# Products with v in every second step, both key chunks of a pair of heads at once

## The chip, the cores and the metric

The kernel runs on one core of a Trainium2 chip. The metric is the device time of one launch in microseconds (us), the median of several runs. The engines of a core work through queues of their own, in order, and wait for each other at semaphores: TensorE (PE in the rows, with its weight loads as PEld), VectorE (DVE), ScalarE (ACT), GpSimd (POOL), and SyncE (SP), which only issues transfers here.

## The reference

A decoder layer on x of shape (2, 256, 128) in float32: a routed self-attention whose result is replaced by rows of the flipped x for the kept half, cross-attention with 16 heads of width 8 to a context of 512 rows, and a mixture of 8 experts, top 2, and a shared one. Each is followed by a residual and a layer norm. The part that the change touches is the cross-attention:

```
q = jnp.einsum('btd,hdk->bhtk', tgt, Wq) + bq
k = jnp.einsum('bsd,hdk->bhsk', src, Wk) + bk
v = jnp.einsum('bsd,hdk->bhsk', src, Wv) + bv
scores = jnp.einsum('bhtk,bhsk->bhts', q, k) * scale
weights = jax.nn.softmax(scores, axis=-1)
out = jnp.einsum('bhts,bhsk->bhtk', weights, v)
```

## The kernel before

**Order.** There is no scheduler. TensorE's order is written out by one loop over steps n = 0 to 57. Steps 0 to 39 are the cross-attention (FIRST_EXPERT is 40), the rest the expert layers. ScalarE and VectorE have loops of their own over the same numbers.

**What a step does on TensorE.** The 32 (batch, head) pairs are worked on in groups g of four heads, four steps to a group. In this order a step issues:

- `scores(n)`, n up to 31 (line 1024): two matmuls, queries by all 512 keys, into one of two double-banked rings. VectorE takes row maxima from it (line 875) and the ring is free again.
- `scores_t(u)` (line 1058): unit u is n - 7 from step 10 on (n - 6 before). It makes the transposed scores of two heads for two key chunks, as two *halves*, one head each, of two matmuls each. Each half goes to a bank of its own, out of three (`e_bank`) that are handed out in turn (`take_slot`). ScalarE takes the exponential of each half into `probs` (line 513), and that frees the bank. So a half can't start until the exponential of the half three slots earlier is done.
- side work through the same three banks: `max_rows(g)` (lines 1067 and 1070) in step 4g + 5, which ScalarE copies out to `q_max` (line 504), and projections of q in steps 10, 14 and 18.
- `p_v(w, cc)` (line 1082): probabilities by v, for the pair w of units 2w and 2w + 1 (four heads), key chunk cc of two. Four column tiles side by side, accumulated in `o_bank`. Each matmul shows as two in the trace, so one call has 8 rows. `probs` holds three pairs. The exponentials of unit 2w wait for `p_v(w - 3, 1)`.
- in steps 31, 32, 33, 35 and 37 one link of the chain that leads from attention to the experts for batch 0: outputs transposed (line 1102), rows transposed (1110), output projection (1119), x2 transposed (1128), router (1138). Between them VectorE and GpSimd work. In steps 36 to 39 the first expert matmuls (`up`, line 1156) are mixed in.

The scores of step n and the transposed ones of unit n - 7 use opposite pairs of TensorE's four row bands, so from step 10 on both run side by side.

The lines that hand out the banks:

```
kind = SLOTS[i - E_BANKS][0]
if kind in BY_ACT:
    pe.wait_ge(slot_act, taken_by_act(SLOTS[i - E_BANKS]))
```

Of the kernel before, what the change touches and what calls it, by code (L numbers as in the profile page):

```python
# [33 lines left out]
UNITS = B * H  # L34
# [10 lines left out]
def max_step(g):  # L45
    return 4 * g + 5


def unit_of(n):

    u = n - 6 if n < 9 else n - 7
    return u if 0 <= u < UNITS and n != 9 else None
# [33 lines left out]
def taken_by_act(item):  # L86

    return sum(before[0] in BY_ACT for before in SLOTS[:SLOT_OF[item] + 1])


def decoder_layer(nc, x_rows, x_flip, row_router, ctx_t, wq_bq, wk_bk, wv, wo_wr, bv_bo_br, w_gate, w_up, w_down, out):
    ctx = ExitStack()
    with ctx:
# [829 lines left out]
        def _(pe):  # L923
            def keep_busy(dst, count):

                for _ in range(count):
                    nc.tensor.matmul(dst[:, 0:P], all_one[:, 0:P], all_one[:, 0:P], start=True, stop=True)  # L927
# [33 lines left out]
            def spread_rows(b):  # L961
                if b == 0:
                    pe.wait_ge(ident_ready, 1)
                pe.wait_ge(rw_ready, b + 1)
                for t in range(TT):
                    last = nc.tensor.transpose(rank_bank[b][:, P * t:P * t + P], rw_wide[:, TT * b + t, :], ident[:, :])
                last.then_inc(rw_rows, 1)
# [35 lines left out]
            def scores(n):  # L1003
                dst = ring[n % 2]
                if n >= 2:
                    pe.wait_ge(maxima, n - 1)
                if n == 0:

                    pe.wait_ge(v_ready, 1)
                if n == 1:  # L1010
                    pe.wait_ge(k_lo_ready, 2)
                g, t, jp = n // 4, n // 2 % 2, n % 2
                b, s = divmod(g, SETS)
                if n % 4 == 0:
                    if g == 0:
                        pe.wait_ge(k_band_ready, 1)
                        pe.wait_ge(q_band_ready, 1)
                    elif b == 0:
                        pe.wait_ge(slot_act, max(taken_by_act(("k0", s)), taken_by_act(("q0", s))))
                    else:  # L1020
                        pe.wait_ge(slot_act, max(taken_by_act(("k1", s)), taken_by_act(("q1s", s // 2))))
                for jj in range(2):
                    band = slice(BAND * (2 * jp + jj), BAND * (2 * jp + jj) + BAND)
                    last = nc.tensor.matmul(dst[:, jj, :], q_band[band, b, s, P * t:P * t + P], k_band[band, b, s, :],  # L1024
                                            start=True, stop=True, tile_position=(band.start, 0))
                last.then_inc(scores_full, 1)
# [20 lines left out]
            def scores_t(u):  # L1047
                g, cp, jp = u // 4, u // 2 % 2, u % 2
                b, s = divmod(g, SETS)
                if u % 4 == 0:  # L1050
                    pe.wait_ge(slot_act, taken_by_act(("max", g)))
                for half in range(2):
                    dst = take_slot(("half", u, half))
                    j = 2 * jp + half
                    band = slice(BAND * j, BAND * j + BAND)
                    for cc in range(2):
                        c = 2 * cp + cc
                        last = nc.tensor.matmul(dst[:, T * cc:T * cc + T], k_band[band, b, s, P * c:P * c + P],  # L1058
                                                q_max[band, g % 2, :], start=True, stop=True, tile_position=(band.start, 0))
                    last.then_inc(slot_full, 1)  # L1060

            def max_rows(g):
                dst = take_slot(("max", g))
                b, s = divmod(g, SETS)
                if g == 0:
                    pe.wait_ge(ident_r_ready, 1)
                nc.tensor.matmul(dst[:, 0:T], ident_r[:, :], q_band[:, b, s, :], start=True, stop=False)  # L1067
                pe.wait_ge(parts_ready, g + 1)
                for t in range(TT):
                    last = nc.tensor.matmul(dst[:, P * t:P * t + P], max_wide[:, g % 2, t, :, :].rearrange("p j r -> p (j r)"),  # L1070
                                            ident_r[:, :], start=False, stop=(t == TT - 1))
                last.then_inc(slot_full, 1)

            def p_v(w, cc):

                g, cp = divmod(w, 2)
                b, s = divmod(g, SETS)
                pe.wait_ge(slot_act, taken_by_act(("half", 2 * w + 1, 1)))
                if w % 4 == 0 and w and cc == 0:
                    pe.wait_ge(o_moved, w // 4)  # L1080
                for j in range(4):
                    last = nc.tensor.matmul(o_bank[32 * j:32 * j + 32, 0:T], v_aug[:, b, 2 * cp + cc, 4 * I_OF[s] + j, :],  # L1082
                                            probs[:, w % 3, j, cc, :], start=(w % 4 == 0 and cc == 0),
                                            stop=(w % 4 == 3 and cc == 1), tile_position=(0, 32 * j))
                if cc == 1:
                    last.then_inc(pv_done, 1)
# [92 lines left out]
            def side(n, item):  # L1179
                kind, i = item  # L1180
                dst = take_slot(item)
                if kind in ("k0", "k1"):
                    if n > 3:
                        keep_busy(dst, 1)
                    last = k_select_into(dst[:, :], int(kind == "k1"), i)
                elif kind == "q0":
                    last = q_select_into(dst[:, 0:T], 0, i)
                elif kind == "q1s":
                    for s in (2 * i, 2 * i + 1):
                        last = q_select_into(dst[:, T * (s % 2):T * (s % 2) + T], 1, s)  # L1190
                elif kind == "x1T":
                    last = x1_transposed_into(dst, 1)
                elif kind == "q1":
                    last = q_proj_into(dst, 1)
                last.then_inc(slot_full, 1)

            chain = (outputs_transposed, rows_transposed, attn_out, x2_transposed, router)
            for n in range(STEPS):
                if n < STEPS_ATT:
                    scores(n)  # L1200
                if unit_of(n) is not None:
                    scores_t(unit_of(n))
                for item in SIDE.get(n, ()):
                    side(n, item)
                if n == 2:

                    pe.wait_ge(v_ready, 2)
                    spread_rows(1)
                for g in range(B * SETS):
                    if n == max_step(g):  # L1210
                        max_rows(g)
                if n in FILLED:
                    if n == FILLED[0]:

                        pe.wait_ge(rank_done, 2)
                    keep_busy(o_bank, 2)
                if n == FIRST_EXPERT - 1:
                    for part in EARLY_UP[n]:
                        up(*part)
                v = n - PV_LAG  # L1220
                if 0 <= v < UNITS and v % 2:
                    p_v(v // 2, 0)
                if 2 <= v <= UNITS and v % 2 == 0:
                    p_v(v // 2 - 1, 1)
                if n < FIRST_EXPERT:
                    for kind, at in zip(chain, CHAIN_AT[0]):
                        if n == at:
                            kind(0)
                if n in EARLY_UP and n < FIRST_EXPERT - 1:
                    for part in EARLY_UP[n]:  # L1230
                        up(*part)
                if n >= FIRST_EXPERT:
                    f = n - FIRST_EXPERT
                    if f + 2 < B * FFNS:
                        up("gate", f + 2)
                        up("up", f + 2)
                    down(f)
                    for kind, at in zip(chain, CHAIN_AT[1]):
                        if n == at:
                            kind(1)  # L1240
# [39 lines left out]
```

## Time and profile before

| what | value |
|---|---|
| median of 3 runs | 122.27 us (121.88 to 122.44) |
| the profiled execution | 122.03 us, of which the span of the trace is 120.3 us |
| TensorE busy | 112.2 us, 93% of the span |
| VectorE, ScalarE, GpSimd busy | 91.8, 73.6, 51.3 us |

The span runs from the first instruction to the last. Start-up and first steps take it up to about 28 us, steps 10 to 31 to about 58 us, the chain to the experts to about 72 us, and the experts to about 112 us. A busy TensorE isn't a TensorE at its peak, as matmuls are pipelined and their ends are modelled. So starts of instructions, not their ends, tell its pace.

### The profile page before, as it was taken

The page shows a single profiled execution, that of the slowest core. Times are in us where ns is not written, and L with a number is a line of the kernel's source. Part 1 is how long each engine was busy: PE and PEld are TensorE (multiplying, and loading weights), DVE is VectorE, ACT ScalarE, POOL GpSimd, SP SyncE. Part 2 cuts the span into 40 slices and gives each one's busy share as a digit, 9 for nine tenths or more (in the row PEclk, how much of TensorE's full clock was granted, in tenths as well). Part 3 has the DMA queues.
Part 4 walks back from the last instruction along what each step waited for, and adds up shares of the span by engine and source line. Part 5 has one row for each costly group of instructions (what it writes and reads, how often), then busy time and mean ns, then how long its engine had stood idle before and what let it go on. Part 6 is the DMA issues. An engine that isn't in the chain of part 4 may idle for free.

```text
span 120.3 us, 2679 instructions
## 1 busy us (share of the span) xinstructions
PE 112.2 (93%) x976; PEld 85.4 (71%) x976; DVE 91.8 (76%) x194; ACT 73.6 (61%) x161; POOL 51.3 (43%) x105
## 2 busy tenths in 40 slices
PE   5998999899999999999997999999999999999920
PEld 5956756685555654655563577999999999999920
DVE  6499599987888788998825357975996799965672
ACT  0865786586988978988767573445465524645200
POOL 7852033489798948659302000222434204422211
PEclk9999999999999999999999999999999999999997
DMA  1846998000000000000000000000000000100001
GB/s 38 240 159 245 195 424 367 0 0 0 3 8 0 0 0 5 0 0 5 0 0 0 5 0 0 0 0 5 0 0 0 3 0 8 44 0 0 5 0 44
DMA packets 2877, 5.43 MB, mean 45 GB/s; under 512 B 432, under 2 KB 2224, under 8 KB 2480
## 3 DMA queue, kind: packets, MB, share of 16 engines
q1 hardware_dynamic: 2000, 4.40, 11.0%
q10 hardware_dynamic: 864, 0.85, 2.2%
q8 instruction: 8, 0.13, 0.5%
q14 instruction: 5, 0.04, 0.1%
HBM read 4.99 MB, written 0.26 MB: 44 GB/s over the span
## 4 chain that ended last, share of the span: by engine, by line
PE 79%; DVE 5%; issue 5%; DMA 4%; POOL 2%; ACT 1%; POOLq 1%; SPq 0%; DVEq 0%
PE ring L1156 21%; PE o_bank L1082 14%; PE e_bank L1173 11%; PE ring L1024 9%; PE e_bank L1058 7%; DMA flip_sb<-x_flip_dram 4%; PE e_bank L944 2%; PE e_bank L1067 2%; PE o_bank L927 1%; PE e_bank L945 1%; PE e_bank L949 1%; PE e_bank L1070 1%; PE e_bank L1119 1%; PE e_bank L981 1%; PE e_bank L927 1%
## 5 line engine op out<-in xcount | busy, mean ns | idle before, releaser
L875 DVE TENSOR_REDUCE neg_max<-ring 128x2 f32<-128x1024 f32 x32 | 38.2, 1222 | 5.9 <-PE ring L1024 5.7
L513 ACT ACTIVATE probs<-e_bank 128x512 f32<-128x512 f32 x64 | 34.3, 596 | 9.1 <-PE e_bank L1058 8.5
L406 POOL TENSOR_TENSOR x<-x,scaled 128x256 f32<-128x256 f32 x14 | 10.4, 744 | 30.0 <-ACT scaled L557 17.8
L1082 PE MATMUL o_bank<-probs,v_aug 128*32 128x256 f32 x256 | 20.2, 391 | 0.0
L1058 PE MATMUL e_bank<-q_max,k_band 32*128 32x256 f32 x128 | 18.8, 325 | 0.3 <-ACT q_max L504 0.3
L1173 PE MATMUL e_bank<-wd_sb,ctx_sb 128*128 128x128 f32 x140 | 18.3, 274 | 0.0
L1173 PEld LDWEIGHTS e_bank<-wd_sb,ctx_sb 128*128 128x128 f32 x140 | 17.0, 191 | 0.0
L1024 PE MATMUL ring<-k_band,q_band 32*128 32x512 f32 x64 | 16.0, 494 | 0.0
L817 DVE SCALAR_TENSOR_TENSOR silu<-tanh_sb,ring 128x512 f32<-128x512 f32 x18 | 12.3, 685 | 4.7 <-ACT tanh_sb L541 4.4
L825 DVE TENSOR_TENSOR ctx_sb<-ring,silu 128x512 f32<-128x512 f32 x18 | 12.4, 691 | 3.6 <-PE e_bank L1173 3.2
L557 ACT ACTIVATE scaled<-e_bank,weight 128x128 f32<-128x128 f32 x24 | 7.5, 366 | 11.8 <-PE e_bank L1173 11.8
L1058 PEld LDWEIGHTS e_bank<-q_max,k_band 32*128 32x128 f32 x128 | 12.5, 183 | 2.0 <-issue 0.9
L1024 PEld LDWEIGHTS ring<-k_band,q_band 32*128 32x128 f32 x64 | 5.9, 181 | 11.0 <-issue 8.7
L541 ACT ACTIVATE tanh_sb<-ring 128x512 f32<-128x512 f32 x18 | 10.8, 602 | 4.6 <-PE ring L1156 4.2
L1156 PE MATMUL ring<-x2t_hi,wg_hi 128*128 128x256 f32 x36 | 11.6, 323 | 0.0
L310 POOL TENSOR_TENSOR rstd<-var_eps,neg_half 128x2 f32<-128x2 f32 x5 | 3.6, 713 | 16.6 <-DVE var_eps L635 11.9
L1156 PE MATMUL ring<-x2t_hi,wu_hi 128*128 128x256 f32 x36 | 10.2, 282 | 0.0
L1156 PE MATMUL ring<-x2t_hi,wu_lo 128*128 128x256 f32 x36 | 10.1, 279 | 0.0
L1156 PE MATMUL ring<-x2t_lo,wu_hi 128*128 128x256 f32 x36 | 10.1, 279 | 0.0
L1156 PE MATMUL ring<-x2t_hi,wg_lo 128*128 128x256 f32 x36 | 10.0, 279 | 0.0
L1156 PE MATMUL ring<-x2t_lo,wg_hi 128*128 128x256 f32 x36 | 10.0, 279 | 0.0
L927 PE MATMUL e_bank<-all_one 128*128 128x128 f32 x34 | 7.0, 376 | 1.3 <-DVE all_one L646 1.3
(172 smaller groups left out, 202.3 us busy)
## 6 DMA issues: line engine op xcount, KB each, us to landing
wg_sb<-w_gate_dram SPq DMA_DIRECT2D x1, 1152.0 KB, 5.1
wu_sb<-w_up_dram SPq DMA_DIRECT2D x1, 1152.0 KB, 8.0
wd_sb<-w_down_dram SPq DMA_DIRECT2D x1, 1152.0 KB, 10.3
ctx_sb<-ctx_t_dram ACTq DMA_DIRECT2D x2, 256.0 KB, 5.6
flip_sb<-x_flip_dram SPq DMA_DIRECT2D x2, 128.0 KB, 5.3
x_sb<-x_rows_dram ACTq DMA_DIRECT2D x1, 128.0 KB, 4.4
x_sb<-x_rows_dram SPq DMA_DIRECT2D x1, 128.0 KB, 5.4
out_dram<-x SPq DMA_DIRECT2D x1, 128.0 KB, 1.8
```

The costliest lines, as they stand in the source:

```text
L406: nc.gpsimd.tensor_tensor(x2_b, x2_b, scaled[:, m % 2, :], ALU.add).then_inc(added, 1)
L513: nc.scalar.activation(probs[:, w % 3, 2 * jp + half, :, :], src[:, :].rearrange("p (c t) -> p c t", c=2), ACT.Exp, scale=SCALE).then_inc( ...
L541: nc.scalar.activation(tanh_sb[:, f % 2, :], g_bank[f % 2], ACT.Tanh, scale=0.5).then_inc(tanh_done, 1)
L817: nc.vector.scalar_tensor_tensor(out=silu2[:, f % 2, :], in0=tanh_sb[:, f % 2, :], scalar=1.0, in1=g_bank[f % 2], op0=ALU.add, op1=ALU.mul ...
L825: nc.vector.tensor_tensor(hidden[:, f % 2, :, :].rearrange("p c t -> p (c t)"), u_bank[f % 2], silu2[:, f % 2, :], ALU.mult).then_inc(hidd ...
L875: nc.vector.tensor_reduce(neg_max[:, g, t, 2 * jp:2 * jp + 2], ring[n % 2][:, :, :], AX.X, ALU.max, negate=True).then_inc(maxima, 1)
L927: nc.tensor.matmul(dst[:, 0:P], all_one[:, 0:P], all_one[:, 0:P], start=True, stop=True)
L1024: last = nc.tensor.matmul(dst[:, jj, :], q_band[band, b, s, P * t:P * t + P], k_band[band, b, s, :], start=True, stop=True, tile_position= ...
L1058: last = nc.tensor.matmul(dst[:, T * cc:T * cc + T], k_band[band, b, s, P * c:P * c + P], q_max[band, g % 2, :], start=True, stop=True, ti ...
L1082: last = nc.tensor.matmul(o_bank[32 * j:32 * j + 32, 0:T], v_aug[:, b, 2 * cp + cc, 4 * I_OF[s] + j, :], probs[:, w % 3, j, cc, :], start= ...
L1156: last = nc.tensor.matmul(dst[f % 2][:, T * c:T * c + T], w[:, e, P * c:P * c + P], x[:, b, :], start=(k == 0), stop=(k == 2))
L1173: last = nc.tensor.matmul(rows_of(f, t), hidden[:, f % 2, c, P * t:P * t + P], wd_sb[:, e, c, :], start=(c == 0), stop=(c == IC - 1))
```

## The change

In the loop over the steps, `p_v(w, 0)` was issued in step 2w + 9 and `p_v(w, 1)` in step 2w + 10. Now both are issued in step 2w + 10, one behind the other. What each computes, its waits, and every other instruction are as before.

```
                 v = n - PV_LAG
-                if 0 <= v < UNITS and v % 2:
-                    p_v(v // 2, 0)
                 if 2 <= v <= UNITS and v % 2 == 0:
+
+                    p_v(v // 2 - 1, 0)
                     p_v(v // 2 - 1, 1)
```

PV_LAG is 8 and UNITS 32. The order of instructions changes on TensorE alone.

TensorE in steps 21 to 24 before, from the end of step 21 (L1067 and L1070 are its `max_rows`), with the semaphores that a row waits on:

```order
L1070 MATMUL e_bank<-ident_r,max_wide 128x128
L1082 MATMUL o_bank<-probs,v_aug 32x256 [waits slot_act]
L1082 MATMUL o_bank<-probs,v_aug 32x256 x3
L1024 MATMUL ring<-k_band,q_band 128x512 [waits maxima]
L1024 MATMUL ring<-k_band,q_band 128x512
L1058 MATMUL e_bank<-q_max,k_band 128x256 [waits slot_act]
L1058 MATMUL e_bank<-q_max,k_band 128x256
L1058 MATMUL e_bank<-q_max,k_band 128x256 [waits slot_act]
L1058 MATMUL e_bank<-q_max,k_band 128x256
L1082 MATMUL o_bank<-probs,v_aug 32x256 [waits slot_act]
L1082 MATMUL o_bank<-probs,v_aug 32x256 x3
```

The same place now:

```order
L1070 MATMUL e_bank<-ident_r,max_wide 128x128
L1024 MATMUL ring<-k_band,q_band 128x512 [waits maxima]
L1024 MATMUL ring<-k_band,q_band 128x512
L1058 MATMUL e_bank<-q_max,k_band 128x256 [waits slot_act]
L1058 MATMUL e_bank<-q_max,k_band 128x256
L1058 MATMUL e_bank<-q_max,k_band 128x256 [waits slot_act]
L1058 MATMUL e_bank<-q_max,k_band 128x256
L1082 MATMUL o_bank<-probs,v_aug 32x256 [waits slot_act]
L1082 MATMUL o_bank<-probs,v_aug 32x256 x3
L1082 MATMUL o_bank<-probs,v_aug 32x256 [waits slot_act]
L1082 MATMUL o_bank<-probs,v_aug 32x256 x3
```

The call that stood at the end of step 21 now stands at the end of step 22, in front of the one that was there already. The scores and transposed scores of step 22 follow those of step 21 with nothing of line 1082 in between.

TensorE in steps 32 to 34, where the chain to the experts runs, as a difference (+ is now, - is before):

```order
 L1058 MATMUL e_bank<-q_max,k_band 128x256 x4
-L1082 MATMUL o_bank<-probs,v_aug 32x256 x4
+L1082 MATMUL o_bank<-probs,v_aug 32x256 x8
 L1110 MATMUL e_bank<-ident,h_rows 128x128 x2
 L1058 MATMUL e_bank<-q_max,k_band 128x256 x4
 L1067 MATMUL e_bank<-q_band,ident_r 128x256
 L1070 MATMUL e_bank<-ident_r,max_wide 128x128 x2
-L1082 MATMUL o_bank<-probs,v_aug 32x256 x4
 L1119 MATMUL e_bank<-wor_sb,ht 128x128 x2
```

Ahead of the transposed rows (line 1110) there is one call more than before in that step, ahead of the output projection (line 1119) one less.

## Rows read from the trace of the kernel before

**Rows 1.** The page: span, TensorE's busy time, granted clock in 40 slices.
```profile
span 120.3 us, 2679 instructions
...
PE 112.2 (93%) x976; PEld 85.4 (71%) x976; DVE 91.8 (76%) x194; ACT 73.6 (61%) x161; POOL 51.3 (43%) x105
...
PEclk9999999999999999999999999999999999999997
```

**Rows 2.** Busy time in one stretch: us, then each engine's busy time and count, clock.
```profile
45.70:50.80 5.10, 5.10 (x63) 2.76 (x59) 4.77 (x5) 4.76 (x11) 3.67 (x9) 1.00 0.00 0
```

**Rows 3.** Timeline of TensorE, steps 21 to 25: start, us, instruction.
```profile
44.20 0.50 PE L1024 MATMUL ring<-k_band,q_band 32*128 32x512 f32 x2
...
44.67 0.39 PE L1067 MATMUL e_bank<-q_band,ident_r 128*128 128x256 f32 x1
...
45.16 0.64 PE L1082 MATMUL o_bank<-probs,v_aug 128*32 128x256 f32 x8
45.73 0.50 PE L1024 MATMUL ring<-k_band,q_band 32*128 32x512 f32 x2
45.74 0.74 PE L1058 MATMUL e_bank<-q_max,k_band 32*128 32x256 f32 x4
46.41 0.64 PE L1082 MATMUL o_bank<-probs,v_aug 128*32 128x256 f32 x8
46.98 0.50 PE L1024 MATMUL ring<-k_band,q_band 32*128 32x512 f32 x2
46.99 0.50 PE L1058 MATMUL e_bank<-q_max,k_band 32*128 32x256 f32 x4
47.45 0.64 PE L1082 MATMUL o_bank<-probs,v_aug 128*32 128x256 f32 x8
...
48.02 0.75 PE L1058 MATMUL e_bank<-q_max,k_band 32*128 32x256 f32 x4
48.70 0.64 PE L1082 MATMUL o_bank<-probs,v_aug 128*32 128x256 f32 x8
49.27 0.50 PE L1024 MATMUL ring<-k_band,q_band 32*128 32x512 f32 x2
```

**Rows 4.** Timeline of ScalarE, the same steps, from narrow stretches.
```profile
44.84 1.08 ACT L513 ACTIVATE probs<-e_bank 128x512 f32<-128x512 f32 x2 [0.22 <-PE e_bank L1058]
45.82 0.38 ACT L504 CAST q_max<-e_bank 128x256 fp32r<-128x256 f32 x1
46.31 1.09 ACT L513 ACTIVATE probs<-e_bank 128x512 f32<-128x512 f32 x2
...
47.62 0.60 ACT L513 ACTIVATE probs<-e_bank 128x512 f32<-128x512 f32 x1 [0.23 <-PE e_bank L1058]
...
48.12 1.08 ACT L513 ACTIVATE probs<-e_bank 128x512 f32<-128x512 f32 x2
```

**Rows 5.** Timeline of VectorE, the same steps.
```profile
46.27 4.77 DVE L875 TENSOR_REDUCE neg_max<-ring 128x2 f32<-128x1024 f32 x4 [0.30 <-PE ring L1024]
```

**Rows 6.** Timeline of TensorE where two calls of p_v already stand together.
```profile
73.00 1.07 PE L1082 MATMUL o_bank<-probs,v_aug 128*32 128x256 f32 x16
74.00 0.39 PE L1156 MATMUL ring<-x2t_hi,wg_hi 128*128 128x256 f32 x1
```

**Rows 7.** Timeline, steps 9 and 10: ScalarE, TensorE.
```profile
28.11 0.37 ACT L477 COPY x1t<-e_bank 128x256 f32<-128x256 f32 x1 [0.32 <-PE e_bank L972]
...
29.31 0.70 PE L981 MATMUL e_bank<-x1t,wqb_sb 128*128 128x256 f32 x2
...
29.94 0.64 PE L1082 MATMUL o_bank<-probs,v_aug 128*32 128x256 f32 x8
```

**Rows 8.** Timeline of TensorE, steps 31 to 35, first rows of links.
```profile
57.11 0.50 PE L1024 MATMUL ring<-k_band,q_band 32*128 32x512 f32 x2
...
59.89 0.44 PE L1110 MATMUL e_bank<-ident,h_rows 128*128 128x128 f32 x2
...
65.83 0.41 PE L1128 MATMUL e_bank<-ident,x 128*128 128x128 f32 x2 [0.81 <-DVE x L641]
```

## The prediction

> **What bounds the kernel now.** I read the page first. TensorE is busy 93% of the span at full clock throughout, and falls off only at the very end [rows 1]. The change moves TensorE's work alone, so the question is what TensorE waits for in steps 10 to 31. In a stretch of one group of four steps, 5.10 us, VectorE is busy 4.77 and ScalarE 4.76 [rows 2]. Three engines are close together there, and the busy time of TensorE can't rank them, since its matmuls overlap. So next I read the starts in the timelines.
>
> TensorE [rows 3]: with all banks free, scores and transposed scores take 46.98 to 47.45 = 0.47 us until p_v starts, p_v takes 47.45 to 48.02 = 0.57 until the next scores, and max_rows takes 44.67 to 45.16 = 0.49. Four steps of 1.04 and one max_rows make 4.65 us. But the group from 44.20 to 49.27 took 5.07. The other 0.42 is in two rows of line 1058 that last 0.74 and 0.75 where their neighbour lasts 0.50. The second half of that unit started 0.25 late, at 48.02 + 0.75 - 0.50 = 48.27. Why 48.27 is in ScalarE's rows: an exponential started at 47.62 and lasted 0.60, to 48.22 [rows 4]. The bank that it freed is the one that this half needed, three slots on, and 0.05 is the way of the semaphore.
>
> So steps 10 to 31 run on a loop: the transposed scores of a unit start, 0.64 us later its first exponential starts (46.98 to 47.62, [rows 3, 4]), 0.60 later that ends, and only then may the second half of the next unit start. That is 0.64 + 0.60 + 0.05 = 1.29 us from one unit to the second half of the next. Today TensorE fills 1.04 of it with its own work, most of that being p_v. In step 21 max_rows fills more, but its copy to q_max takes a bank too.
>
> VectorE is the second limit: four reductions take 4.77 us [rows 5]. Since the ring has two halves, it needs scores only once in 1.2 us.
>
> **The change, part by part.** It adds and removes no instruction. p_v(w, 0) moves from the odd step 2w + 9 to the even one behind it, so odd steps lose 0.57 us of cover for the loop, and even steps get it where nothing waits for it.
>
> *Two calls together.* Where the trace has them already, two calls take 73.00 to 74.00 = 1.00 us, not 2 x 0.57 [rows 6]. I take 1.00. The other bound is 1.14, if the saving belongs to that place.
>
> *A pair without max_rows* (steps 23 and 24, from the start of scores in one odd step to the next). Step 23 begins at 0 and has no p_v. Its first exponential starts at 0.64 and ends at 1.24, so the second half of step 24's unit starts at 1.29, though TensorE was ready for it at 0.47. From such a late half to p_v it is 48.27 to 48.70 = 0.43 [rows 3], so p_v starts at 1.72 and two calls end at 2.72. Before, it was 46.98 to 49.27 = 2.29. Cost: +0.43.
>
> *A pair with max_rows* (steps 21 and 22). max_rows takes a slot between two units, so now the first half waits for the first exponential of step 21 and the second half for the second. The two exponentials end 45.92 - 44.20 = 1.72 after the step began [rows 3, 4]. The second half starts at 1.77, p_v at 2.20, and the pair ends at 3.20. Before: 44.20 to 46.98 = 2.78. Cost: +0.42. The projections of q in steps 14 and 18 lie behind the late half and ahead of p_v, in both orders.
>
> *How often.* Odd step to odd step from 11 to 31: ten pairs, five of each kind, 5 x 0.43 + 5 x 0.42 = 4.25 us. For the first pair (step 9 to 11) the copy that holds its bank is at 28.11 + 0.37 = 28.48. So the second half starts at 28.53, the projection at 28.96, p_v 0.63 later (29.31 to 29.94) at 29.59, and two calls end at 30.59, against 29.94 + 0.57 = 30.51 [rows 7]: +0.08.
>
> *Other engines.* VectorE gets its scores late rather than early: a group becomes 5.92 us against its 4.77, so it idles and hides nothing. ScalarE starves during the double p_v. The exponentials of unit 2w wait for p_v(w - 3, 1), whose step doesn't move. The copies of o_bank wait for it too; they fall in the 0.64 before a new exponential.
>
> *The chain to the experts.* Ahead of the transposed rows, step 32 now has two calls. By the sum above, the late half (the outputs' link in step 31 takes a slot, as max_rows does) comes 1.77 after scores(31), p_v at 2.20, the rows at 3.20. Before: 59.89 - 57.11 = 2.78 [rows 8]. +0.42. In step 33 the output projection gets rid of its call: -0.57. Ahead of x2 TensorE sat idle 0.81 us [rows 8], so what moves in steps 34 and 35 is hidden, with the wait for x2 as the end. Then steps 36 and 38 get +0.43 each and 37 loses 0.57: +0.29. Steps 39 and 40 had their two calls together already. Sum: +0.14. From there TensorE runs through the experts in the same order, and the end moves with it.
>
> **Sum**, against the profiled execution's own 122.03 us: 122.03 + 0.08 + 4.25 + 0.14 = 126.5. The median of before is 0.24 above that execution, so a median of about 126.6 to 126.7. I take 126.6.
>
> **Bounds.** Two calls at 1.14 for 15 pairs: +2.1. The late half to p_v at 0.43 is from a step where scores run beside it. In the new order scores have run by then, and a half alone may be quicker. Two halves side by side took 0.46 (46.99 to 47.45) and the late one 0.43 [rows 3], so I give it at most 0.1 off, an estimate: 15 x 0.1 = -1.5. The gap from an odd step's transposed scores to the next scores is not shown, but TensorE waits 0.8 us there anyway, so it costs nothing. Ends: 125.0 and 128.6.
>
> **The rivals.**
> *Fewer switches win (faster).* Switching TensorE from four column tiles to row bands costs: two calls apart are 0.14 us dearer than two together [rows 3, 6]. If the exponentials weren't what it waits for, 15 pairs would save 15 x 0.14 = 2.1 us: 119.9 on the own time, 120.2 as a median. VectorE's 4.77 a group would still let 0.28 of 5.07 go. This is decided by the wait in front of the second half: it is 0.25 now and may grow by no more than 0.14 for it not to be slower. I find 0.82 (1.29 - 0.47), so it grows by 0.57, four times the 0.14. Against this rival speak the end at 48.22 and the start at 48.27; 5%.
> The Trainium skill has this rule in TensorEngine Tiling (Array Packing), section Tiling Modes: changing the tiling mode, not just the tile, drains TensorE. By it alone the time would be that 120.2; the trace agrees that calls together are cheaper, by the 0.14.
> *The loss and the saving cancel (no change).* If VectorE's ring set the pace, reordering TensorE's work inside two steps would leave a group at 5.07 us: 122.3. For it: VectorE busy 4.77 of 5.10 [rows 2]. Against: it had to wait for scores even now, 0.30 at 46.27 [rows 5]. 3%.
> *The clock falls.* TensorE will idle over a quarter of steps 11 to 31. If the granted clock went to its lower level there, the group's 4.65 us less 2 x 0.14 would double to 8.7 against 5.92, and five groups would cost 14 us more: 140. Against: in steps 33 to 36, with idle TensorE up to 0.81 us, it stayed at full [rows 1, 8]. 2%.
> *The forecast*, slower by about 4.3 us: 90%.
>
> **The numbers.** About 0.5% (0.6 us) is what a measurement can tell from no change. The forecast's own bounds are 125.0 and 128.6. The range for 8 in 10 takes most of both: 125.2 to 127.9. Slower: 90% and the clock's 2%. Same 3%, faster 5%.
>
> **What would show each step.** In the new trace the distance of scores from one odd step to the next is 2.7 us without max_rows and 3.2 with it. The rows of line 1058 in even steps last over a microsecond as a group (or have a gap of about 0.8), ended by the exponential of line 513. Line 1082 stands in rows of x16 that take 1.00. ScalarE's exponentials wait for line 1058 far more than now, and VectorE waits for line 1024 by some 1 us a group more. The links of the chain start 4.3 us later (transposed outputs less), the expert stage keeps its length. I'm wrong if a half starts before the exponential three slots back has ended, if 1.00 isn't the price of two calls, or if the group stays near 5.1 us.

## The result and the profile after

The changed kernel takes 126.48 us in the median, against 122.11 us of before, which has a fourth run beside the three of the table above: ratio 1.0366, 95% interval 1.0344 to 1.0388. That is 4.4 us slower. The profiled execution took 126.44 us with a span of 124.7 us. A few executions took longer, mostly at a lower mean granted clock (131.46 us at 0.956 of the changed one here, 126.34 to 128.32 us at 0.937 to 0.946 of the one before in later runs; one of the kernel with both calls in the odd step took 253.99 us at 1.0), and all ratios leave such executions out, while medians count them.

The page after:

```profile
span 124.7 us, 2679 instructions
...
PE 112.6 (90%) x976; PEld 87.2 (70%) x976; DVE 91.4 (73%) x194; ACT 73.7 (59%) x161; POOL 51.5 (41%) x105
...
PEclk9999999999999999999999999999999999999998
```

Busy times are within 2 us of those of [rows 1] and the clock is the same; the waits grew. The timeline of TensorE for steps 21 to 25 (start, us, instruction, in brackets the idle time before and its releaser), against [rows 3]:

```profile
46.27 0.50 PE L1024 MATMUL ring<-k_band,q_band 32*128 32x512 f32 x2
...
46.71 0.38 PE L1067 MATMUL e_bank<-q_band,ident_r 128*128 128x256 f32 x1
...
47.20 0.50 PE L1024 MATMUL ring<-k_band,q_band 32*128 32x512 f32 x2
47.57 0.98 PE L1058 MATMUL e_bank<-q_max,k_band 32*128 32x256 f32 x4
48.48 1.07 PE L1082 MATMUL o_bank<-probs,v_aug 128*32 128x256 f32 x16
49.48 0.50 PE L1024 MATMUL ring<-k_band,q_band 32*128 32x512 f32 x2
...
49.83 0.39 PE L1024 MATMUL ring<-k_band,q_band 32*128 32x512 f32 x2
...
50.78 0.49 PE L1058 MATMUL e_bank<-q_max,k_band 32*128 32x256 f32 x2 [0.56 <-ACT probs L513]
51.20 1.07 PE L1082 MATMUL o_bank<-probs,v_aug 128*32 128x256 f32 x16
52.20 0.50 PE L1024 MATMUL ring<-k_band,q_band 32*128 32x512 f32 x2
```

From step 21 to 23 it is 46.27 to 49.48 = 3.21 us (2.78 before), from 23 to 25 it is 49.48 to 52.20 = 2.72 (2.29 before). Scores of step 24 start at 49.83, 0.35 after those of step 23, and then no instruction of TensorE starts until 50.78, when the second half may. Why 50.78 is in ScalarE's rows, against [rows 4], and VectorE's, against [rows 5]:

```profile
50.13 2.06 ACT L513 ACTIVATE probs<-e_bank 128x512 f32<-128x512 f32 x4 [0.87 <-PE e_bank L1058]
```
```profile
50.03 2.35 DVE L875 TENSOR_REDUCE neg_max<-ring 128x2 f32<-128x1024 f32 x2 [0.85 <-PE ring L1024]
52.74 2.35 DVE L875 TENSOR_REDUCE neg_max<-ring 128x2 f32<-128x1024 f32 x2 [0.36 <-PE ring L1024]
```

The first exponential starts at 50.13, 0.64 after the transposed scores of step 23 (with 49.48), and at 0.60 long it ends at 50.73. ScalarE had idled 0.87 before it. VectorE waits 0.85 and 0.36 in a group, where it waited 0.30. The waits over the whole run show the same, first before the change, then after it:

```profile
ACT probs L513 <- PE e_bank L1058: 8.5, 19, 1.3
DVE neg_max L875 <- PE ring L1024: 5.7, 13, 1.1
```

```profile
ACT probs L513 <- PE e_bank L1058: 11.8, 17, 1.3
...
DVE neg_max L875 <- PE ring L1024: 10.3, 15, 1.5
PEld e_bank L1058 <- ACT probs L513: 6.7, 18, 0.8
```

The last row (us in total, times, longest) is a wait that the profile of before has no row for: weight loads of line 1058 that wait for exponentials.

The chain to the experts, timeline of TensorE, against [rows 8]:

```profile
61.33 0.50 PE L1024 MATMUL ring<-k_band,q_band 32*128 32x512 f32 x2
...
64.55 0.44 PE L1110 MATMUL e_bank<-ident,h_rows 128*128 128x128 f32 x2
...
66.16 0.71 PE L1119 MATMUL e_bank<-wor_sb,ht 128*128 128x128 f32 x4
...
69.93 0.41 PE L1128 MATMUL e_bank<-ident,x 128*128 128x128 f32 x2 [1.08 <-DVE x L641]
```

The last four matmuls of the program, before and now:

```profile
114.55 0.61 PE L1173 MATMUL e_bank<-wd_sb,ctx_sb 128*128 128x128 f32 x4
118.96 0.61 PE L1173 MATMUL e_bank<-wd_sb,ctx_sb 128*128 128x128 f32 x4
```

### The profile page after: what moved, and what is told of

Its sections match the earlier page's. It is cut to its first block, busy times and chain, and to the rows that moved or that the text cites. A ratio compares the mean times of both kernels' runs of the same rounds, so it can differ in the third digit from the quotient of the medians.

```text
span 124.7 us, 2679 instructions
## 1 busy us (share of the span) xinstructions
PE 112.6 (90%) x976; PEld 87.2 (70%) x976; DVE 91.4 (73%) x194; ACT 73.7 (59%) x161; POOL 51.5 (41%) x105
## 4 chain that ended last, share of the span: by engine, by line
PE 77%; DVE 6%; issue 5%; ACT 4%; DMA 3%; POOL 1%; POOLq 1%; DVEq 0%
PE ring L1156 20%; PE o_bank L1082 12%; PE e_bank L1173 11%; PE e_bank L1058 10%; PE ring L1024 8%; DMA x_sb<-x_rows_dram 3%; ACT probs L513 3%; PE e_bank L944 2%; PE e_bank L1067 2%; PE o_bank L927 1%; PE e_bank L945 1%; PE e_bank L949 1%; PE e_bank L1070 1%; PE e_bank L1119 1%; PE e_bank L981 1%
## 5 line engine op out<-in xcount | busy, mean ns | idle before, releaser
L875 DVE TENSOR_REDUCE neg_max<-ring 128x2 f32<-128x1024 f32 x32 | 37.9, 1220 | 10.5 <-PE ring L1024 10.3
L1058 PE MATMUL e_bank<-q_max,k_band 32*128 32x256 f32 x128 | 20.2, 320 | 3.2 <-ACT probs L513 2.9
L1082 PE MATMUL o_bank<-probs,v_aug 128*32 128x256 f32 x256 | 17.1, 385 | 0.0
L1024 PE MATMUL ring<-k_band,q_band 32*128 32x512 f32 x64 | 14.7, 478 | 0.0
L1082 PEld LDWEIGHTS o_bank<-probs,v_aug 128*32 128x32 f32 x256 | 6.7, 109 | 5.1 <-ACT probs L513 0.3
```

Source lines behind the costliest of these rows:

```text
L875: nc.vector.tensor_reduce(neg_max[:, g, t, 2 * jp:2 * jp + 2], ring[n % 2][:, :, :], AX.X, ALU.max, negate=True).then_inc(maxima, 1)
```

## The experiments

The time of the kernel before that stands beside a run was measured on the same chip, next to it. Distances are those from the start of scores in one odd step to the next, from each run's own trace: w even means a pair with max_rows, w odd one without.

**Half of the pairs.** The two calls together for pairs w = 1, 3, 5, 7, 9 alone, and for 2, 4, 6, 8, 10 alone:

```
-                if 0 <= v < UNITS and v % 2:
+                if 0 <= v < UNITS and v % 2 and v // 2 not in (1, 3, 5, 7, 9):
                     p_v(v // 2, 0)
                 if 2 <= v <= UNITS and v % 2 == 0:
+                    if v // 2 - 1 in (1, 3, 5, 7, 9):
+                        p_v(v // 2 - 1, 0)
                     p_v(v // 2 - 1, 1)
```

> The order of before, with the two calls of p_v together for pairs w = 1, 3, 5, 7, 9 alone (steps without max_rows). Bank theory (the late half of the transposed scores waits for an exponential that odd steps no longer cover): +0.43 us for each of the five, so 122.1 + 2.15 = 124.3, with two-step distances of 2.72 for these pairs and 2.78 for the others. Rival, a cost that comes with the steady pattern only (an engine that falls behind over many steps): below 1 us, since every second pair stays as it was. Rival, the switch saving decides: 5 x 0.14 faster, 121.4.

> The same for pairs w = 2, 4, 6, 8, 10 alone (steps with max_rows, whose own slot lies between two units). Bank theory: +0.42 us each, 124.2, with two-step distances of 3.20 for these pairs and 2.29 for the others. If max_rows itself gave cover (its 0.49 us of TensorE work in the odd step), the cost would be 5 x (0.43 - 0.49), nothing: 122.1. Together with the odd pairs the two must add up to the 4.25 us of the whole change's steps 11 to 31.

Measured: odd pairs 124.15 us, ratio 1.0166 (1.0127 to 1.0205); even pairs 124.31 us, ratio 1.0203 (1.0129 to 1.0278, wide because one of its four executions took 125.92); before 122.34. The timeline of the odd-pairs kernel, steps 23 to 27:

```profile
48.64 0.50 PE L1024 MATMUL ring<-k_band,q_band 32*128 32x512 f32 x2
...
49.94 0.50 PE L1058 MATMUL e_bank<-q_max,k_band 32*128 32x256 f32 x2 [0.26 <-ACT probs L513]
51.37 0.50 PE L1024 MATMUL ring<-k_band,q_band 32*128 32x512 f32 x2
...
54.15 0.50 PE L1024 MATMUL ring<-k_band,q_band 32*128 32x512 f32 x2
```

The pair without max_rows takes 48.64 to 51.37 = 2.73 us, its untouched neighbour 51.37 to 54.15 = 2.78. In the even-pairs kernel it is the other way:

```profile
48.32 0.50 PE L1024 MATMUL ring<-k_band,q_band 32*128 32x512 f32 x2
...
50.61 0.50 PE L1024 MATMUL ring<-k_band,q_band 32*128 32x512 f32 x2
...
53.82 0.50 PE L1024 MATMUL ring<-k_band,q_band 32*128 32x512 f32 x2
```

The pair without max_rows takes 2.29 there, the one with it 3.21. From step 9 to 31 the odd pairs cost 2.21 us (32.11 against 29.90), the even ones 2.18 (32.08), together 4.39, and the whole change 4.37 (34.27). So each pair pays for itself, at once, and there is no cost of a steady pattern. max_rows gives no cover, as its own slot takes away what its work would fill.

**Work put into the idle places.** Three matmuls of ones in each even step from 12 to 30, in the changed kernel and in the one before:

```
+                if n >= 12 and n % 2 == 0:
+                    keep_busy(dst[:, 0, :], 3)
                 for jj in range(2):
```

> The changed kernel, with three matmuls of ones more (128 columns, some 0.11 us each plus the switch, about 0.45 us in all) at the start of each even step from 12 to 30, into the ring bank that the scores then overwrite. Eleven times 0.45 is 4.5 to 5 us of extra TensorE work. Bank theory: TensorE is idle 0.8 us in each of these places, so the time stays at 126.5 within 0.3. Rival, TensorE's own work is the limit in these steps: 131.

> The kernel before, with the same three matmuls in the same places. Bank theory: even steps have only 0.25 us of idle before the late half, so about 0.2 of each 0.45 shows, ten or eleven times: 122.1 + 2.1 = 124.2. If TensorE's work were the limit in both kernels alike, both would rise by the same 4.5 to 5 us.

Measured: 126.72 us in the changed kernel (ratio to before 1.0372, 1.0332 to 1.0411), 130.57 us in the one before (1.0679, 1.0649 to 1.0709). The three matmuls cost more than I had put down: they show as six rows, and 0.11 us each had been counted for three, which is the likely reason. Timeline of the changed kernel with them, steps 23 to 25 (lines are two further down there):

```profile
49.86 0.50 PE L1026 MATMUL ring<-k_band,q_band 32*128 32x512 f32 x2
...
50.30 0.94 PE L927 MATMUL ring<-all_one 128*128 128x128 f32 x6
51.16 0.50 PE L1026 MATMUL ring<-k_band,q_band 32*128 32x512 f32 x2
51.17 0.50 PE L1060 MATMUL e_bank<-q_max,k_band 32*128 32x256 f32 x4
51.60 1.07 PE L1084 MATMUL o_bank<-probs,v_aug 128*32 128x256 f32 x16
52.60 0.50 PE L1026 MATMUL ring<-k_band,q_band 32*128 32x512 f32 x2
```

They take 50.30 to 51.16 = 0.86 us (0.82 in a pair with max_rows), so ten of them are 8.4 us of work. In the changed kernel they fit into the idle places almost to the hundredth: the pair takes 52.60 - 49.86 = 2.74, not 2.72, and the time grows by some 0.2 us. In the kernel before the ten cost 8.2 us. Its timeline with them, steps 21 to 23:

```profile
48.15 0.50 PE L1026 MATMUL ring<-k_band,q_band 32*128 32x512 f32 x2
48.16 0.71 PE L1060 MATMUL e_bank<-q_max,k_band 32*128 32x256 f32 x4
...
51.80 0.50 PE L1026 MATMUL ring<-k_band,q_band 32*128 32x512 f32 x2
```

The pair takes 3.65 us, 0.87 more than without the filler. The contrast of the two kernels is stronger than I had expected, but the 124.2 for the kernel before was a miss, for two reasons. The filler had too low a price. And I had let it fill the 0.25 us that the late half of the even step waits. It does end that wait, but a new one opens: now the half of the odd step is late (its row lasts 0.71, not 0.50), as the transposed scores of the step before started only 1.01 us earlier. So nothing is won from step 21 on, and the whole filler shows; in the three pairs without max_rows ahead of that, 0.13 to 0.25 us of it does go into idle time.

**Shorter exponentials.** The loop's own length is what is changed here, in both kernels. They leave out the exponentials of 448 columns in 512, so their outputs are not those of the layer; only their times count:

```
-                    nc.scalar.activation(probs[:, w % 3, 2 * jp + half, :, :], src[:, :].rearrange(...),
+                    nc.scalar.activation(probs[:, w % 3, 2 * jp + half, 0, 0:64], src[:, 0:64],
...
-                                            probs[:, w % 3, j, cc, :], ...
+                                            probs[:, w % 3, j, 0, 0:64].unsqueeze(1).to_broadcast([P, 4, 64]), ...
```

> The kernel before with short exponentials: each takes 64 columns of its 512, and p_v reads these 64 four times over, so TensorE's work keeps its size and the exponentials of the other columns are left out. An exponential then takes some 0.24 us, not 0.60. Bank theory: the loop from one unit to the next's second half is 0.64 + 0.24 + 0.05 = 0.93, under the 1.04 that single calls cover, so the 0.25 us waits go: a group is 4.65 to 4.75 us, held by TensorE's work and VectorE's 4.6, not 5.07. Time 122.1 - 5.5 x 0.35 = 120.2. Rival, VectorE or TensorE held it anyway: 122.

> The changed kernel with the same short exponentials. Bank theory: without max_rows a pair takes 0.93 + 0.43 + 1.00 = 2.36 us, with it about 1.13 + 0.43 + 1.00 = 2.56, a group 4.92 against 5.92. Time 126.5 - 5 x 1.0 = 121.5, so what the change costs falls from 4.4 us to about 1.3. Rival, the cost is that of bunched p_v calls for VectorE or for TensorE's own order: the two kernels stay 4.4 us apart.

Measured: 119.65 us (ratio 0.9802, 0.9787 to 0.9818) and 120.25 us (0.9862, 0.9843 to 0.9881), before 122.02. The 4.4 us between the two orders shrink to 0.7 (the ratios' difference, and the spans of 117.8 and 118.5 us). The timeline of the changed order with short exponentials, steps 21 to 24:

```profile
43.71 0.50 PE L1024 MATMUL ring<-k_band,q_band 32*128 32x512 f32 x2
...
44.64 0.50 PE L1024 MATMUL ring<-k_band,q_band 32*128 32x512 f32 x2
44.64 0.60 PE L1058 MATMUL e_bank<-q_max,k_band 32*128 32x256 f32 x4
45.18 1.07 PE L1082 MATMUL o_bank<-probs,v_aug 128*32 128x256 f32 x16
46.18 0.50 PE L1024 MATMUL ring<-k_band,q_band 32*128 32x512 f32 x2
```

A pair with max_rows takes 46.18 - 43.71 = 2.47 us; in the order of before it takes 2.51. So where the half waits for no more than 0.1 (its row lasts 0.60, not 0.50), two calls together are the faster order, by 0.04. A pair without max_rows takes 2.35 against 2.02: there the loop of 0.93 still isn't covered by the 0.47 of the odd step. From step 9 to 31 the two traces have 28.74 and 27.54 us, so the loop's part of the cost went from 4.37 to 1.20, close to the 1.3 put down. I had expected 121.5 for the changed order and got 120.25. The pair with max_rows came out 0.1 shorter than put down, and from step 31 to the last four matmuls the trace has 56.96 us where the changed kernel has 57.63, so most of what the changed order waits for in the chain's steps goes too. In the order of before it is 57.47 with short exponentials and 57.44 without. With short exponentials the order of before is held by VectorE:

```profile
43.00:53.00 10.00, 10.00 (x131) 5.25 (x127) 9.97 (x9) 4.08 (x21) 7.89 (x20) 1.00 0.01 2
```

That is 9.97 of 10 us from its step 21 on, so it couldn't have shown a larger lead.

**Both calls in the odd step.** The call that was in the even step moves one ahead:

```
                 if 0 <= v < UNITS and v % 2:
                     p_v(v // 2, 0)
+                    p_v(v // 2, 1)
-                if 2 <= v <= UNITS and v % 2 == 0:
-                    p_v(v // 2 - 1, 1)
```

> The order of before, with both calls of every pair in the odd step 2w + 9 instead of the even one: p_v(w, 1) moves one step ahead. Bank theory: now the even steps lack cover, and the half that waits is in the odd steps; a pair still takes 1.29 + 0.43 + 1.00 = 2.72 us without max_rows (0.43 more than before), and 0.49 more with it, 3.21. So the time is that of the changed kernel within 0.5 us: 126.5. Rival, what costs is that p_v(w, 0) comes late (its probabilities stay in use longer, or max_rows lacks cover): then having both calls early costs nothing, 122.

> Both calls of every pair in the odd step once more, as the first run of it came out at 127.1 to 128.1 us, 1 us above what the sum gave, with a profile that can't be compared. If the bank loop is all of it, distances from one odd step to the next are 2.72 us without and 3.2 with max_rows, and the rest of the 1 us lies in the chain to the experts: in steps 31, 33, 35 and 37 each link now stands behind two calls, +0.43 each where the link is what the chain waits for. If the distances are longer, something besides the loop costs.

Measured: 128.05 us (ratio 1.0478, 1.0442 to 1.0515) and in the second run 127.08 us (1.0398, 1.037 to 1.0426). Early is no better than late, so what costs isn't that p_v(w, 0) came late. The second run's trace has, from step 28 on:

```profile
56.85 0.50 PE L1024 MATMUL ring<-k_band,q_band 32*128 32x512 f32 x2
...
58.08 0.50 PE L1058 MATMUL e_bank<-q_max,k_band 32*128 32x256 f32 x2 [0.49 <-ACT probs L513]
...
59.06 1.07 PE L1082 MATMUL o_bank<-probs,v_aug 128*32 128x256 f32 x16
60.06 0.50 PE L1024 MATMUL ring<-k_band,q_band 32*128 32x512 f32 x2
```

Step 28 to 30, 56.85 to 60.06, is 3.21 us, and those without max_rows are 2.72, as in the changed kernel. The late half is now the odd step's. By the ratios the two runs are 1.4 and 0.4 us over the changed kernel. In the trace nothing is added up to the transposed rows (64.51 - 27.03 = 37.48 us after step 9's scores, in the changed kernel 64.55 - 27.06 = 37.49). The output projection, behind two calls in step 33, starts 67.08 - 27.03 = 40.05 us after them, in the changed kernel 66.16 - 27.06 = 39.10. What follows can't be compared, as this trace's granted clock is low for most of 70 to 80 us; how much of the 0.95 remains at the end isn't shown.

**The two places where it pays.** Of the 15 pairs, the sum gave a gain for two, w = 12 and w = 14. One kernel has both calls together for these alone, a second also has pair 13's in the odd step 35, ahead of the transposition of x2. Pairs 12 and 14:

```
-                if 0 <= v < UNITS and v % 2:
+                if 0 <= v < UNITS and v % 2 and v // 2 not in (12, 14):
                     p_v(v // 2, 0)
                 if 2 <= v <= UNITS and v % 2 == 0:
+                    if v // 2 - 1 in (12, 14):
+                        p_v(v // 2 - 1, 0)
                     p_v(v // 2 - 1, 1)
```

> The order of before, with the two calls together for pairs w = 12 and 14 alone. w = 12: its first call leaves its place ahead of the output projection in the chain to the experts (0.57 us earlier there), and comes back in step 34, where TensorE has idle time until x2 is there. w = 14: in steps 37 and 38 TensorE has no wait, so only the saving for two calls together counts, 0.14. By the same sums as the forecast: 122.1 - 0.57 - 0.14 = 121.4, 0.6% faster than before. If the chain were held by something else (VectorE or ScalarE), only the 0.14 would be left: 122.0.

> The order of the tail kernel (pairs 12 and 14 with both calls in the even step), and pair 13 with both calls in the odd step 35, ahead of the transposition of x2. TensorE idles 0.58 us there until x2 is ready, and the second call costs 0.43. It leaves its place between the transposed scores of step 36 and the first expert matmuls, 0.57 us; those then wait for VectorE's two copies of x2 transposed, some 1.34 us after the transposition starts for the second of them, so about 0.3 of the 0.57 shows. 121.25 - 0.3 = 120.95, 0.9% faster than before. If the expert matmuls wait in full, 121.2.

> The tail kernel once more (pairs 12 and 14 with both calls in the even step), beside the next on one chip: 0.6% faster than before, as in its first run.

> The tail kernel with pair 13's calls together in step 35, beside it on one chip. In the trace of its first run the transposed scores of step 37 started 2.05 us after the transposition of x2, in the tail kernel 2.25. So it should be 0.2 us faster than the tail kernel, less than the two runs on different chips could tell.

Measured: 121.25 us, ratio 0.9943 (0.9929 to 0.9958), and again 121.35, 0.9940 (0.9923 to 0.9956). With pair 13: 121.07, 0.9937 (0.9923 to 0.9952), and again 121.13, 0.9920 (0.9904 to 0.9937). The chain in the second run of the first of them:

```profile
65.30 0.41 PE L1128 MATMUL e_bank<-ident,x 128*128 128x128 f32 x2 [0.52 <-DVE x L641]
...
67.55 0.51 PE L1058 MATMUL e_bank<-q_max,k_band 32*128 32x256 f32 x4
```

and of the second:

```profile
64.35 1.07 PE L1082 MATMUL o_bank<-probs,v_aug 128*32 128x256 f32 x16
65.51 0.41 PE L1128 MATMUL e_bank<-ident,x 128*128 128x128 f32 x2
...
67.56 0.51 PE L1058 MATMUL e_bank<-q_max,k_band 32*128 32x256 f32 x4
```

From the transposition of x2 (65.30, 65.51) to the transposed scores of step 37 (67.55, 67.56) it is 2.25 us in the first and 2.05 in the second. From scores(31) to the transposition of x2 both have 8.17 us, where before it was 8.72, so the 0.57 put down for the call that left its place is there as 0.55. Both kernels beat the one before in both of their runs. That the second beats the first by 0.2 us is in the traces and in the medians of their runs side by side (121.35, 121.13), but their intervals overlap, so it stays likely and not shown.

## Why the prediction was right

*The loop.* It predicted 1.29 from a unit to the second half of the next; the trace has 49.48 to 50.78 = 1.30. Pairs of 2.72 and 3.20 us came out at 2.72 and 3.21.
*How often.* 0.08 + 4.25 = 4.33 was put down for step 9 to step 31, and 61.33 - 27.06 = 34.27 against 57.11 - 27.21 = 29.90 is 4.37. The first pair, put down as +0.08, has 27.06 to 30.44 = 3.38 against 27.21 to 30.51 = 3.30.
*Two calls together* take 48.48 to 49.48 = 1.00.
*The chain.* From step 31 the transposed rows start after 3.22 us (2.78 before), the transposition of x2 after 8.60 (8.72 before). So it is -0.12 up to there, where -0.15 was put down. The last four matmuls start after 118.96 - 61.33 = 57.63, where before it was 114.55 - 57.11 = 57.44: +0.19 in all, against +0.14. The start of the program was 0.15 us shorter in this execution, which no term had. 4.37 + 0.19 - 0.15 = 4.41, and the spans differ by 4.4. That the total met the sum's 4.47 to less than 0.1 is in part chance, as this offset took back more than the other terms were over.
*The rivals.* That fewer switches win has something to it: where the wait is nearly gone, the pair with max_rows is 0.04 us faster (2.47 against 2.51), and in both traces of the kernel with pairs 12 and 14 together the stretch from x2's transposition to the last four matmuls is 48.62 us, 0.10 less than before, where pair 14 should have saved 0.14. It falls on the size of the wait, as the filler shows. VectorE as the pace setter fell with VectorE's own waits, which went from 5.7 to 10.3 us. The clock stayed at its upper level in the profiled execution: 1.00 from 46.27 to 52.20 us, where the profile has TensorE busy for 5.37 of 5.93 us. The prediction's idle quarter comes out of its own count (4.37 us of work in 5.92); by the profile's busy time, with its modelled ends, it is a tenth.

One step was stated wrongly in a detail that costs nothing: the scores of an even step start 0.35 us after those of the odd step, not 0.47. The transposed ones of the same step then wait anyway. In front of the late half the profile has its weight loads wait up to 0.8 us, as put down (0.82), but the matmul's own row has only 0.56 of idle time before it, since the modelled end of the one before lies later.

Three expectations behind it missed. The filler's 0.45 us was 0.86, and in the kernel before it filled hardly any idle time on balance. The kernel with both calls in the odd step was to be within 0.5 us of the changed one; that holds for its second run (0.4) and not for its first (1.4). I had left out what its calls do ahead of the links of the chain, and what else made the first run longer isn't shown. The changed order with short exponentials was 1.2 us faster than put down, half of that behind step 31.

What wasn't tried is a kernel with a fourth bank. That the banks are the limit rests on the wait ending with the exponential, on the filler and on the short exponentials.

## What to carry to other kernels

When matmuls hand their results to another engine through a few PSUM banks in turn, count the time from one handing over to the next bank being free (here 0.64 + 0.60 + 0.05), and see what work stands in between in the queue: that work is free, and must be spread evenly. Taking it from one gap and adding it to the next makes the first wait longer and gives nothing back in the second. Two calls of one kind together save a little (0.14 us here), which pays only where the engine has nothing to wait for, or where the place it clears is on a chain.

## What the runs showed of the hardware

Scores on one pair of row bands cost next to nothing beside transposed scores on the other: in the changed kernel with filler, both together took 51.16 to 51.60 = 0.44 us, and the transposed scores of step 37 alone, in the kernel before, 68.08 to 68.51 = 0.43.

In the changed kernel with filler, three full-array float32 matmuls of 128 columns between matmuls on row bands took 0.86 us, six rows in the trace, against the 1.00 us that 16 rows on four column tiles took.

In the second run with both calls in the odd step, TensorE's granted clock was at its lower level for most of one stretch:

```profile
60.00:70.00 10.00, 8.62 (x89) 5.30 (x89) 5.01 (x12) 6.51 (x14) 2.02 (x5) 1.00 0.01 2
70.00:80.00 10.00, 9.62 (x61) 6.52 (x50) 3.31 (x9) 3.53 (x8) 0.06 (x1) 0.55 0.01 2
```

In the 10 us ahead of the fall it was busy 8.62 us. Whether the idle time had to do with it isn't shown; the low mean clocks of the kernel before, in the section on the result, came with less of it.
